# A scan without GpSimd, and a choice of experts made chunk by chunk, in a two-layer decoder

### What is the reference?

```python
def selective_scan(u, delta, A, Bp, Cp, Dp):
    delta_A = jnp.exp(jnp.einsum('bld,dn->bldn', delta, A))
    delta_B_u = jnp.einsum('bld,bln,bld->bldn', delta, Bp, u)
    def step(x, inp):
        dA_t, dBu_t, C_t = inp
        x = dA_t * x + dBu_t
        y = jnp.einsum('bdn,bn->bd', x, C_t)
        return (x, y)
...
```

```python
scores = jax.nn.sigmoid(logits)
scores_grouped = (scores + router_bias).reshape(T, G, E // G)
top2, _ = jax.lax.top_k(scores_grouped, 2)
_, top_groups = jax.lax.top_k(top2.sum(-1), TKG)
...
_, top_k_index = jax.lax.top_k(masked, K)
tkw = jnp.take_along_axis(scores, top_k_index, axis=-1)
tkw = tkw / tkw.sum(-1, keepdims=True) * ROUTED_SCALE
...
routed = (down[unsort].reshape(T, K, H) * tkw[..., None]).sum(axis=1)
shared = _silu(x @ sw_gate) * (x @ sw_up) @ sw_down
return (routed + shared)
```

### What does the change do?

Scan: GpSimd's product with B and ScalarE's copy of the spread row go; VectorE multiplies each chunk's spread row with B straight from its bank, in four pieces placed around the product with C. The two halves of a split that GpSimd made for the first chunks go to VectorE as well.

Expert layer: the choice is made per chunk of 448 tokens and cut into 20 parts. The first chunk's parts run before the experts; those of the next chunk each follow one expert of this chunk. The two shared experts come first in a chunk, with rows of ones straight from the inputs. The first weights are loaded and split earlier. Loops over chunks are written out.

```diff
@@ DVE, scan @@
-        for i in range(MG):
+        def drive(i, c):
+            cols = slice(CHUNK * c, CHUNK * c + CHUNK)
+            dve.wait_ge(m_rpm.sem, m_rpm.at(NCH * i + c + 1))
+            v.tensor_tensor(m_dbu[:, i % 2, cols], ps[:, 5 + 2 * (c % 2), 0:CHUNK], m_bb[:, cols], ALU.mult).then_inc(m_dbe.sem, 1)
+        def scan(i):
             dve.wait_ge(m_rpe.sem, m_rpe.at(NCH * (i + 1)))
-            dve.wait_ge(m_dbu_rdy.sem, m_dbu_rdy.at(i + 1))
+            dve.wait_ge(m_dbe.sem, m_dbe.at(NCH * (i + 1)))
             if i >= 4:
                 dve.wait_ge(m_ymm.sem, m_ymm.at((i - 4) // MQ + 1))
             v.tensor_tensor_scan(m_h[:, i % 4, :], m_da[:, i % 2, :, :].rearrange("p a b -> p (a b)"), m_dbu[:, i % 2, :],
                                  0.0, ALU.mult, ALU.add).then_inc(m_scan.sem, 1)
+        def weigh(i):
+            h = m_h[:, i % 4, :]
             dve.wait_ge(m_scan.sem, m_scan.at(i + 1))
-            v.tensor_tensor(m_h[:, i % 4, :], m_h[:, i % 4, :], m_cc[:], ALU.mult).then_inc(m_hc.sem, 1)
+            v.tensor_tensor(h, h, m_cc[:], ALU.mult).then_inc(m_hc.sem, 1)
+        for c in range(NCH):
+            drive(0, c)
+        for i in range(MG):
+            scan(i)
+            if i + 1 < MG:
+                drive(i + 1, 0)
+                drive(i + 1, 1)
+            weigh(i)
+            if i + 1 < MG:
+                drive(i + 1, 2)
+                drive(i + 1, 3)
@@ ACT, scan @@
-                copy(m_dr[:, i % 2, CHUNK * c:CHUNK * c + CHUNK], ps[:, bank + 1, 0:CHUNK]).then_inc(m_rpe.sem, 1)
@@ POOL, scan @@
-        for i in range(MG):
-            pool.wait_ge(m_rpe.sem, m_rpe.at(NCH * (i + 1)))
-            if i >= 2:
-                pool.wait_ge(m_scan.sem, m_scan.at(i - 1))
-            p.tensor_tensor(m_dbu[:, i % 2, :], m_dr[:, i % 2, :], m_bb[:], ALU.mult).then_inc(m_dbu_rdy.sem, 1)
@@ PE, spread_rows @@
                 if NCH * i + c >= 2:
                     pe.wait_ge(m_rpe.sem, m_rpe.at(NCH * i + c - 1))
+                    pe.wait_ge(m_dbe.sem, m_dbe.at(NCH * i + c - 1))
@@ DVE, experts @@
+        for part in range(ROUTE_PARTS):
+            choose(0, part)
...
         def chunk(c, last):
             expert(NEX * c + 1, 1)
-            with dve.Fori(1, NEX // 2) as i:
+            if not last:
+                for part in range(ROUTE_PARTS):
+                    expert(NEX * c + 2 + part, part % 2)
+                    choose(c + 1, part)
+            with dve.Fori(1 if last else 1 + ROUTE_PARTS // 2, NEX // 2) as i:
@@ ACT, experts @@
+        choice_out(0)
+        for c in range(NCH - 1):
+            with act.Fori(0, NEX // 2 - 2) as i:
+                for j in range(2):
+                    expert(NEX * c + 2 * i + j, j)
+            choice_out(c + 1)
+            with act.Fori(NEX // 2 - 2, NEX // 2) as i:
@@ SP, experts @@
+        def keep_choice(c):
+            cols = slice(CHUNK * c, CHUNK * c + CHUNK)
+            sp.wait_ge(r_te.sem, r_te.at(c + 1))
+            sp.dma_start(rw_dram[:, cols], r_wt[:, cols]).then_inc(r_st.sem, 16)
         def load_chunk(c, last):
+            for e in range(2):
+                load_routing(c, a["c_ones"][e, cols], e, e)
+                load_gate_up(NEX * c + e + 2, e, e)
+                load_down(NEX * c + e + 1, 0 if e else NE + 1, 1 - e)
+            if c == 0:
+                keep_choice(0)
+            sp.wait_ge(r_st.sem, r_st.at(16 * (c + 1)))
+            for lo, hi in ((1, NEX // 2 - 2), (NEX // 2 - 2, NEX // 2 - 1)):
+                with sp.Fori(lo, hi) as i:
...
+                if lo == 1 and not last:
+                    keep_choice(c + 1)
@@ PE, experts: after the experts 1 to 28 of a chunk @@
+            if not last:
+                turn_choice(c + 1)
```

More of the change, by code:

```diff
@@ L64, in at @@
         return count + self.credit
+ROUTE_PARTS = 20
 class Chain:
@@ L139, in build @@
     m_out = sb("m_out", [DI, D])
-    pad_base = cursor[0]
     m_pad = sb("m_pad", [DI, NSEQ, S + 2])
@@ L161, in build @@
     m_end = cursor[0]
-    cursor[0] = pad_base
-    m_dr = sb("m_dr", [128, 2, T])
     cursor[0] = t1_base
@@ L284, in build @@
     r_rden = sb("r_rden", [TILE, NT])
-    r_wt = sb("r_wt", [NEX, T])
+    r_wt = sb("r_wt", [NE, T])
     cursor[0] = phase_base
     e_xhi = sb("e_xhi", [128, KD, T], F32R)
+    cursor[0] = after_q
     e_wgu = sb("e_wgu", [128, 2, 2 * D])
@@ L302, in build @@
     e_xlo = sb("e_xlo", [128, KD, T], F32R)
-    rw_dram = nc.dram_tensor("route_rows", (NEX, T), F32, kind="Internal").ap()
+    rw_dram = nc.dram_tensor("route_rows", (NE, T), F32, kind="Internal").ap()
     x_ld = sig("x_ld")
@@ L322, in build @@
     m_dbc_ev, m_bcm, m_bce = sig("m_dbc_ev"), sig("m_bcm"), sig("m_bce")
-    m_dbu_rdy, m_scan, m_hc, m_ymm = sig("m_dbu_rdy"), sig("m_scan"), sig("m_hc"), sig("m_ymm")
+    m_dbe, m_scan, m_hc, m_ymm = sig("m_dbe"), sig("m_scan"), sig("m_hc"), sig("m_ymm")
     m_rpm, m_rpe, m_yev = sig("m_rpm"), sig("m_rpe"), sig("m_yev")
-    m_at, m_hi, m_lo, m_loq, m_sel = sig("m_at"), sig("m_hi"), sig("m_lo"), sig("m_loq"), sig("m_sel")
+    m_at, m_hi, m_lo, m_sel = sig("m_at"), sig("m_hi"), sig("m_lo"), sig("m_sel")
     a_ld = [sig(f"a_ld{j}") for j in range(2)]
@@ L515, in load_down, with load_routing @@
             sp.dma_start(e_wd[:, j, :], a["W_exp"][e][:, 2 * D:3 * D]).then_inc(e_dld[j].sem, 16)
-        def load_routing(c, e, j):
+        def load_routing(c, row, e, j):
             sp.wait_ge(e_upr.sem, e_upr.at(NEX * c + e - 1))
-            sp.dma_start(e_tw[:, j, :], rw_dram[e, bass.ds(CHUNK * c, CHUNK)].partition_broadcast(128)
-                         ).then_inc(e_tld[j].sem, 16)
-        def load_chunk(c, last):
[L524 to L529, removed]
+            sp.dma_start(e_tw[:, j, :], row.partition_broadcast(128)).then_inc(e_tld[j].sem, 16)
@@ new lines, in keep_choice @@
+        def keep_choice(c):
+            cols = slice(CHUNK * c, CHUNK * c + CHUNK)
+            sp.wait_ge(r_te.sem, r_te.at(c + 1))
+            sp.dma_start(rw_dram[:, cols], r_wt[:, cols]).then_inc(r_st.sem, 16)
+        def load_chunk(c, last):
+            cols = slice(CHUNK * c, CHUNK * c + CHUNK)
[9 more added lines that the diff above has]
+                    for j in range(2):
+                        e = 2 * i + j
+                        load_routing(c, rw_dram[e - 2, cols], e, j)
+                        load_gate_up(NEX * c + e + 2, e, j)
+                        load_down(NEX * c + e + 1, e - 1, 1 - j)
+                if lo == 1 and not last:
+                    keep_choice(c + 1)
@@ L530, in load_chunk @@
             for j in range(2):
                 e = NEX - 2 + j
-                load_routing(c, e, j)
+                load_routing(c, rw_dram[e - 2, cols], e, j)
                 if not last:
-                    load_gate_up(NEX * c + e + 2, j, j)
+                    load_gate_up(NEX * c + e + 2, NE + j, j)
                 if not (last and j == 1):
-                    load_down(NEX * c + e + 1, (e + 1) % NEX, 1 - j)
-        sp.wait_ge(xt_rdy.sem, xt_rdy.at(6 * NT))
-        load_gate_up(0, 0, 0)
@@ L540, in _ @@
[L540 to L547, removed]
+                    load_down(NEX * c + e + 1, NE if j else NE - 1, 1 - j)
+        load_gate_up(0, NE, 0)
+        load_gate_up(1, NE + 1, 1)
+        load_down(0, NE, 0)
+        for c in range(NCH):
+            load_chunk(c, c == NCH - 1)
@@ L640, in _ @@
             v.tensor_tensor(half(m_du, h), dl, half(m_u, h), ALU.mult).then_inc(m_dl.sem, 1)
[L641 to L645, removed]
-        dve.wait_ge(m_bce.sem, m_bce.at(2 * NCH))
-        for i in range(MG):
+            dve.wait_ge(m_hi.sem, m_hi.at(2 * h + 1))
+            v.tensor_tensor(half(m_dllo, h), dl, half(m_dlhi, h).bitcast(F32), ALU.subtract).then_inc(m_lo.sem, 1)
+            dve.wait_ge(m_hi.sem, m_hi.at(2 * h + 2))
+            v.tensor_tensor(half(m_dulo, h), half(m_du, h), half(m_duhi, h).bitcast(F32), ALU.subtract).then_inc(m_lo.sem, 1)
+        dve.wait_ge(m_bce.sem, m_bce.at(2 * NCH))
+        def drive(i, c):
+            cols = slice(CHUNK * c, CHUNK * c + CHUNK)
+            dve.wait_ge(m_rpm.sem, m_rpm.at(NCH * i + c + 1))
+            v.tensor_tensor(m_dbu[:, i % 2, cols], ps[:, 5 + 2 * (c % 2), 0:CHUNK], m_bb[:, cols], ALU.mult).then_inc(m_dbe.sem, 1)
+        def scan(i):
             dve.wait_ge(m_rpe.sem, m_rpe.at(NCH * (i + 1)))
-            dve.wait_ge(m_dbu_rdy.sem, m_dbu_rdy.at(i + 1))
+            dve.wait_ge(m_dbe.sem, m_dbe.at(NCH * (i + 1)))
             if i >= 4:
@@ L864, in _ @@
             return
-        dve.wait_ge(w_ld[5].sem, w_ld[5].at(4 * 16))
-        dve.wait_ge(r_ex.sem, r_ex.at(1))
-        flat = lambda t: t[:].rearrange("p a b -> p (a b)")
+        dve.wait_ge(w_ld[5].sem, w_ld[5].at(3 * 16))
         def step(ins):
@@ L873, in step @@
             dve.wait_ge(ch.sem, ch.all())
[L875 to L915, removed]
+        def choose(c, part):
+            ts = slice(TPC * c, TPC * c + TPC)
```

(169 more changed lines are left out.)

9 lines of the change are left out of this document (removed).

### What did one profiled run look like?

One profiled execution on the slowest core, in us unless ns is written; L12 is line 12 of the kernel. 1 busy time (PEld: TensorE's weight loads), 2 busy tenths in 40 slices (PEclk: granted clock), 3 DMA queues, 4 the chain that ended last, 5 costly groups with the idle time before them and its releaser, 6 DMA issues. The chain is left out here.

```text
span 2772.3 us, 53063 instructions
## 1 busy us (share of the span) xinstructions
PE 2502.5 (90%) x16921; PEld 1671.0 (60%) x16921; DVE 1644.8 (59%) x2591; ACT 1231.4 (44%) x2433; POOL 1441.6 (52%) x1200
## 2 busy tenths in 40 slices
PE   5667999699999999999999998899888589999997
PEld 2444666355555555555555655777666478888886
DVE  4896777555566556656563323566455646666665
ACT  3442222355554555455454112344344256666654
POOL 0571565466676666666664000454255246566664
PEclk8566999799999999999999999999699689999998
DMA  1000100000000000000000200000000055555554
GB/s 45 0 0 14 34 26 20 28 16 21 24 18 18 21 23 18 18 21 23 18 18 14 69 0 2 1 0 0 1 1 0 10 149 164 156 166 149 163 164 132
DMA packets 97668, 122.43 MB, mean 44 GB/s; under 512 B 18481, under 2 KB 75405, under 8 KB 97614
## 3 DMA queue, kind: packets, MB, share of 16 engines
q1 hardware_dynamic: 97614, 121.71, 15.2%
HBM read 112.12 MB, written 2.08 MB: 41 GB/s over the span
## 5 line engine op out<-in xcount | busy, mean ns | idle before, releaser
L1091 ACT ACTIVATE b_pt<-ps 125x448 f32<-125x448 f32 x768 | 393.9, 547 | 407.3 <-PE ps L1683 386.8
L1366 POOL TENSOR_TENSOR b_sum<-b_pt 125x448 f32<-125x448 f32 x384 | 432.0, 1145 | 216.4 <-PE ps L1708 196.8
L730 DVE TENSOR_REDUCE b_mx<-ps 128x1 f32<-128x500 f32 x672 | 402.2, 671 | 161.0 <-PE ps L1667 161.0
L1699 PE MATMUL ps<-b_pt,b_kvr 125*64 125x448 f32 x1536 | 331.0, 551 | 12.4 <-ACT q_ctx L953 12.4
L1681 PE MATMUL ps<-q_all,b_khi 128*125 (+1 forms) x768 | 300.7, 392 | 3.6 <-DMA b_q<-b_mrow 2.4
L1465 POOL TENSOR_TENSOR e_gulo<-e_wgu,e_guhi 128x512 fp32r<-128x512 f32 x136 | 192.0, 1412 | 173.4 <-ACT e_guhi L953 171.6
L1683 PE MATMUL ps<-b_q,b_klo 128*125 128x448 f32 x768 | 281.4, 366 | 0.0
L1667 PE MATMUL ps<-b_khi,b_q 96*128 96x500 f32 x672 | 255.2, 430 | 5.4 <-DVE b_khi L725 5.4
L1958 PE MATMUL ps<-e_xhi,e_guhi 128*128 (+1 forms) x544 | 201.0, 370 | 10.4 <-issue 10.4
L722 DVE TENSOR_TENSOR b_klo<-ps,b_khi 64x375 fp32r<-64x375 f32 x128 | 69.9, 546 | 235.1 <-ACT b_khi L953 233.2
L1423 POOL TENSOR_TENSOR n_km<-n_kf,n_hm 128x448 f32<-128x448 f32 x128 | 115.7, 935 | 163.4 <-ACT n_kf L953 163.4
(11 more groups left out here) (265 smaller groups left out, 5015.8 us busy)
## 6 DMA issues: line engine op xcount, KB each, us to landing
e_wgu<-in_W_exp SPq DMA_DIRECT2D x136, 256.0 KB, 2.7
e_tw<-route_rows SPq DMA_DIRECT2D x136, 224.0 KB, 3.3
e_wd<-in_W_exp SPq DMA_DIRECT2D x136, 128.0 KB, 2.4
b_kv<-in_ctx SPq DMA_DIRECT2D x32, 375.0 KB
b_rrep<-b_rec SPq DMA_DIRECT2D x256, 28.0 KB, 1.8
a_wq<-in_Wq SPq DMA_DIRECT2D x16, 128.0 KB, 2.1
a_wo<-in_Wo_T SPq DMA_DIRECT2D x16, 128.0 KB, 2.1
x_tok<-in_x SPq DMA_DIRECT2D x1, 1792.0 KB, 10.0
```

The source lines that it names most:

```text
L730: v.tensor_reduce(b_mx3[:, j, k // 3, k % 3:k % 3 + 1], ps[:, k % 3, 0:4 * KP], AX.X, ALU.max).then_inc(b_mxd.sem, 1)
L1091: nc.scalar.activation(b_pt[:, c % 4, CHUNK * g:CHUNK * g + CHUNK], ps[0:KP, 3 + (2 * c + g) % 3, 0:CHUNK], ACT.Exp).then_inc(b_exp.sem, 1)
L1366: ins = p.tensor_tensor(b_sum[:, half], b_pt[:, 2 * u % 4, half], b_pt[:, 2 * u % 4 + 1, half], ALU.add)
L1699: ins = mm(ps[64 * g:64 * g + 64, 6, 0:CHUNK], b_kvr[:, c, :], b_pt[:, c % 4, CHUNK * g:CHUNK * g + CHUNK], start=c == 0, stop=c == KC - 1 ...
```

### How fast was the old version?

| | |
|---|---|
| time, median of 3 runs (lowest to highest) | 2783.83 us (2778.21 to 2784.49) |
| time of the profiled execution | 2774.22 us |
| its span | 2772.3 us |
| TensorE busy | 2502.5 us (90%) |
| VectorE busy | 1644.8 us (59%) |
| GpSimd busy | 1441.6 us (52%) |
| ScalarE busy | 1231.4 us (44%) |

### What was predicted before the run?

The prediction took VectorE to bound the first layer's scan and TensorE the expert layer once it runs. Gains of about 6 us and 12 us sum to 18 us less: 2766 us, 8 in 10 between 2746 and 2782.

### Faster or slower?

Run time went down by 1.2%.

| | before | after |
|---|---|---|
| time, median (lowest to highest), 4 runs each | 2781.44 us (2778.21 to 2784.49) | 2749.38 us (2746.18 to 2753.64) |
| ratio after / before (95% interval) | | 0.9884 (0.9866 to 0.9901), 28 to 37 us less |
| time of the profiled execution | 2774.22 us | 2753.64 us |
| its span | 2772.3 us | 2751.8 us |

The pair of profiles differs by 20.5 us of span, the medians by 32.1: the profiled execution of before was faster than all of its timed ones in this table, and the one of after was the slowest of its four. The profiles are therefore used here for where the time lies, and the ratios for how much.

The account below looks back on a forecast made before the run.

Parts of the forecast that it names:

- The scan, 6 us: First layer's scan: cycle about 8.5 us, 1 us less, times twelve; start some 5 us earlier; net about 6 us gained.
- state sums fall in front of three scans: Scan: three of four batches, 5.17 us each, fall before a scan needing their buffer: 2 to 4.4 us three times.
- The start of the experts, 33 us: Expert layer's start: shared experts first and a quarter of the choice ahead shrink the hold-up by about 33 us.
- the net of the expert layer, 12 us: Expert layer: about 33 us gained at its start, less choice parts, SyncE's waits, transposes and copies: 12 us gained.
- The parts of the choice between experts: Expert layer, VectorE: three quarters of the choice between experts, every second one without slack: about 10 us lost.
- SyncE's wait: Expert layer: SyncE waits for each next chunk's choice before loading further routing rows and weights: about 3 us, three times.
- Turning and copying out the choice: Expert layer: transposes and copies of the choice cost 1 to 2 us.
- The forecast's way to the other side: Whole kernel: choice parts, some 12 us a chunk, delay TensorE; state sums cost 13, SyncE 7 a chunk: about 2793 us.

### Why the forecast had the right main cause and too small a gain

The forecast was 2766 us, 18 less; measured were 2749 us, 32 less (28 in a second timing). The range, 2746 to 2782, held it. The main cause of the outcome is the one that was named: **the experts no longer wait for the whole choice.** The first product of an expert starts 34.4 us earlier after the norm ahead of it (63.2 to 28.9 us), and the new expert layer alone took 18 us (13 to 23) off.

**The scan, 6 us: right in its terms and its net.** It said that GpSimd's product stretches VectorE's product with C, that four pieces at 0.6 us replace it and save 1 us a cycle, that the first scan starts 5 us earlier, and that state sums fall in front of three scans for 2 to 4.4 us. With the scan alone changed the kernel took 2771.1 instead of 2779.0 us (7 us by the ratio, 4 to 11). The product with C fell from 5.35 to 2.02 us, a step from scan to scan from 9.5 to about 8.6, the first scan began at 100.0 instead of 105.6 us, and three scans waited 3.0, 4.0 and 2.9 us for the state sums. The saving of the steps and these waits cancel: from the first scan to the last product with C both kernels take 110.3 us, and the gain is the earlier start alone. That GpSimd's work stretches VectorE's is shown by a product of GpSimd that nobody reads, put beside each scan of the changed kernel: 27 to 30 us more, 22.8 of them on the scans, which grew from 3.89 to 5.79 us.

**The start of the experts, 33 us: right.** It is 34.4 us by the first product: 19.7 from the shorter choice, 14.6 from the wait for routing rows that is gone (so the two traces; no run changes one of them alone). By the fourth expert it is some 4 us less, because the first three steps take 16.0 us instead of 12.1. Of these, 2.6 us are a wait of the first expert for ScalarE, which copies out the turned choice and loads a function table ahead of its activation.

**The step that failed is the net of the expert layer, 12 us**, which alone measured 18: its deductions were mis-sized in both directions, and one gain was put at nothing.

- Not counted at all: writing out the loops over chunks ended ScalarE's table loads, 1.28 us in every second expert, in chunks 2 and 3. With ScalarE's loop alone written out in the kernel before, the time fell by 6 us (3 to 9). The written-out loops were part of the change, but the forecast gave them no price.
- The parts of the choice between experts were put at 10 us, since VectorE was taken to have no slack in every second expert. With 19 of 20 parts left out the steps of the three chunks were 5.7 us shorter, and the time 6.9 us. The row behind the 10 us, an e_h of 1.72 us with no idle before it, was 0.6 us of work and 1.1 us of waiting for GpSimd; whether that is why the parts cost less, no run shows.
- SyncE's wait was put at 3 us a chunk, 9 in all. With only the store moved behind the chunk's loads the kernel took 2734.1 us, 15.3 less than the changed kernel, and the five steps behind the 30th expert were 15.2 us shorter over the three chunks: the wait costs 15 us, 5 a chunk, or some more by the second timing (18). The forecast gave no working for its 3 us. In the changed kernel the routing row was issued 7.7 us after the load ahead of it, with the store moved 0.6 us after that.
- Turning and copying out the choice was put at 1 to 2 us. With the store moved the chunk's last steps take 18.3 to 18.6 us, against 18.5 in the kernel before, so nothing of it is seen there; what it costs at the layer's start is in the 4 us above.

With these sizes the expert layer gains 34.4 - 4 - 5.7 - 15.3 + 6 = 15 us, and the profiles show 17; the timed 18 is close to both. With the scan's 7 that makes some 25 us, 7 more than forecast. The two timings of the whole change, 32 (28 to 37) and 28 us (23 to 33), lie above; that is within what the intervals of the parts allow, and whether the parts are worth a little more together stays open. Errors in both directions partly cancelled, so that the layer's net came out nearer than its terms was luck.

The forecast's way to the other side, about 2793 us, does not follow from the terms that it lists: with 36 us for the parts, 13 for the state sums and 21 for SyncE they add up to about 2805.

### What carries over to other kernels?

Before moving work between VectorE and GpSimd, look at whether their long instructions run beside each other or in turns. In turns, a long row holds the other engine's time: here a product lost 3.3 us of waiting and VectorE took on 2.4 us of pieces, so under 1 us a step was left, and three waits of the scan for a buffer, which it had not had before, took that back. When a large choice gates a loop, cut it by the loop's chunks and put work that doesn't need it first; but ask for each queue in order what stands behind the new wait, since a store that waits for a late result holds back all loads written after it. And count the instructions that a rewritten loop loses or gains, table loads among them, before taking it as neutral.

### What did the runs show of the hardware that was not expected?

GpSimd and VectorE did not share, they took turns. With GpSimd's 128x1792 product 0.02 us ahead, the scan took 6.90 us instead of 3.89; in the kernel before, where the scan was 0.07 us ahead, it kept its 3.88 us, GpSimd took 7.61, and the following product 5.65 instead of 2.02. VectorE's pieces with one side in PSUM took 1.14 us for two beside GpSimd, as without it (1.13). The Trainium skill, "SBUF — State Buffer", section "Who interferes with whom", describes an exclusive lock between these two engines: whoever starts first keeps it, an instruction of VectorE with two inputs in SBUF meets it, one with a single input in SBUF does not. These rows agree with each of the three.

Executions differ where the program does not. One stretch of the second layer ahead of the experts, between the square roots of two norms (1716.7 to 1990.3 us in the kernel before), holds the same numbers of TensorE, VectorE and GpSimd instructions in all nine profiles, and took 266.9 us at a granted clock of 0.96 in one and 277.3 us at 0.92 in another. The four kernels with GpSimd in the scan have the four longest of these stretches (273.6 to 277.3 us, against 266.9 to 272.6); whether the scan has a part in that, no run tests. A pair of single profiles can therefore be 10 us off in what it says of the whole.
